# Mixer queries: relu and exp parts of the feature map multiplied separately by the key-value sums

### Which function is being tuned?

```python
q = (x @ Wq).reshape(N, L, H, D)          # N = 1, L = 6250, H = 8, D = 32
Q = jax.nn.elu(q) + 1.0                   # relu(q) + exp(min(q, 0))
K = jax.nn.elu(k) + 1.0
KV = jnp.einsum('nshd,nshv->nhdv', K, v)
Z = 1.0 / (jnp.einsum('nlhd,nhd->nlh', Q, K.sum(axis=1)) + ATT_EPS)
msg = jnp.einsum('nlhd,nhdv,nlh->nlhv', Q, KV, Z) * L
msg = _layernorm(msg.reshape(N, L, C) @ Wm, g1, b1)
h = jax.nn.relu(jnp.concatenate([x, msg], axis=-1) @ W1) @ W2
return x + _layernorm(h, g2, b2)
...
x = x + gnn(xn, ...) + mix(xn[None], ...)[0]
```

### What was edited?

Since min(exp(q), 1) = exp(min(q, 0)) = exp(-relu(-q)), ScalarE now computes relu(-q) into `QE`, relu(q) into `QT`, waits for the first of these, and then takes exp of -`QE` in place. The sum of the two parts is no longer formed: TensorE multiplies both `QT` and `QE` with `KVX` and accumulates the two products in the same bank. VectorE's step and its place in `DVE_AT` are gone, and ScalarE releases TensorE itself.

```diff
-DVE_AT = (2, 4, 8, 11)
+DVE_AT = (4, 8, 11)
...
                     for c in range(CC):
-                        ins = TE.matmul(bank[b][:, c * (P + HC):(c + 1) * (P + HC)], lhsT=QT[:, c, i * P:(i + 1) * P], rhs=KVX[:, c, :],
-                                        start=True, stop=True)
+                        to = bank[b][:, c * (P + HC):(c + 1) * (P + HC)]
+                        TE.matmul(to, lhsT=QT[:, c, i * P:(i + 1) * P], rhs=KVX[:, c, :], start=True, stop=False)
+                        ins = TE.matmul(to, lhsT=QE[:, c, i * P:(i + 1) * P], rhs=KVX[:, c, :], start=False, stop=True)
                     ins.then_inc(full[b], 1)
...
                     both = bank[b][:, 0:CC * w].rearrange("p (c n) -> p c n", c=CC)
-                    A.activation(QE[:, :, 0:w], both, ACT.Exp)
+                    A.activation(QE[:, :, 0:w], both, ACT.Relu, scale=-1.0)
                     A.activation(QT[:, :, 0:w], both, ACT.Relu).then_inc(empty[b], 1)
+                    A.wait_ge(empty[b], k)
+                    A.activation(QE[:, :, 0:w], QE[:, :, 0:w], ACT.Exp, scale=-1.0).then_inc(q_elu, 1)
...
             until = half_steps()
-            elu, ap, nrm, bas = DVE_AT
+            ap, nrm, bas = DVE_AT
...
                 if g < MG:
-                    yield from until(g, elu)
+                    yield from until(g, ap)
                     n = len(mtiles(g))
-                    w = n * P
-                    b, k = psum.at("wq", g)
-                    V.wait_ge(empty[b], k)
-                    V.scalar_tensor_tensor(out=QT[:, :, 0:w], in0=QE[:, :, 0:w], scalar=1.0, in1=QT[:, :, 0:w],
-                                           op0=ALU.min, op1=ALU.add).then_inc(q_elu, 1)
-                if g < MG:
-                    yield from until(g, ap)
                     halves = []
```

### Where does the old version spend its time?

The page is one execution under the profiler, slowest core; times in us unless marked ns, Lnnn a source line. Parts: engine busy times, 40 slices in busy tenths (PEclk is TensorE's granted clock), DMA queues, the critical chain, the costliest instruction groups (busy, mean ns, idle before and its releaser), DMA issues.

```text
span 2468.4 us, 37644 instructions
## 1 busy us (share of the span) xinstructions
PE 2001.9 (81%) x10414; PEld 1494.5 (61%) x10414; DVE 1664.5 (67%) x4120; ACT 1463.7 (59%) x4981; POOL 1182.7 (48%) x1207
## 2 busy tenths in 40 slices
PE   6999998985888887887887888888888774823999
PEld 5865555543666666666766667666667653611666
DVE  8957765552778877787877878778887774636111
ACT  6845554552567776777776667767777664620222
POOL 0033334326565665565655556566566613661231
PEclk9999999997899999999998989999999986965999
DMA  5868879997788888788887878888888718851120
GB/s 182 306 233 323 323 303 281 351 380 231 236 258 258 277 267 254 245 259 254 269 257 242 267 231 272 259 260 267 259 266 263 249 64 249 278 181 28 41 62 30
DMA packets 271666, 587.06 MB, mean 238 GB/s; under 512 B 45058, under 2 KB 185672, under 8 KB 264802
## 3 DMA queue, kind: packets, MB, share of 16 engines
q0 software_dynamic: 93936, 387.70, 46.9%
q1 hardware_dynamic: 177522, 196.94, 25.3%
HBM read 407.93 MB, written 176.99 MB: 237 GB/s over the span
## 4 chain that ended last, share of the span: by engine, by line
PE 48%; DVE 19%; issue 11%; ACT 9%; another core or an unknown queue 8%; DVEq 2%; DMA 2%; POOL 0%; SPq 0%; POOLq 0%; ACTq 0%
PE bank L962 8%; PE bank L781 7%; ACT arena L1329 6%; PE bank L946 5%; PE bank L1130 4%; PE bank L1119 4%; PE bank L760 4%; DVE arena L1933 3%; DVE arena L2026 3%; PE bank L927 2%; DVE arena L1943 2%; PE bank L629 2%; PE bank L842 2%; DVE arena L1990 2%
## 5 line engine op out<-in xcount | busy, mean ns | idle before, releaser
L2317 POOL DMA_INDIRECT arena<-table,arena x880 | 865.8, 984 | 572.1 <-PE bank L962 242.3
L1329 ACT ACTIVATE arena<-arena 128x64 f32<-128x64 f32 x3448 | 840.9, 340 | 0.0
L962 PE MATMUL bank<-arena 128*128 128x260 f32 x1760 | 476.4, 410 | 131.0 <-issue 71.7
L962 PEld LDWEIGHTS bank<-arena 128*128 128x128 f32 x1760 | 331.4, 199 | 236.1 <-issue 160.6
L1933 DVE TENSOR_TENSOR arena<-bank,arena 128x512 f32<-128x512 f32 x440 | 301.5, 686 | 207.5 <-remote 164.2
L946 PE MATMUL bank<-arena 128*128 128x256 bf16 x2640 | 346.1, 281 | 22.1 <-issue 13.8
L946 PEld LDWEIGHTS bank<-arena 128*128 128x128 bf16 x2640 | 265.4, 101 | 88.9 <-issue 17.6
L1943 DVE TENSOR_REDUCE arena<-arena 128x16 f32<-128x1024 f32 x220 | 267.8, 1217 | 17.2
L781 PE MATMUL bank<-arena 64*128 64x512 f32 x832 | 213.0, 627 | 20.0 <-DVE arena L1675 11.6
L2026 DVE TENSOR_TENSOR arena<-arena,bank 128x260 f32 x440 | 184.5, 419 | 37.5 <-remote 24.2
L1213 ACT COPY arena<-bank 128x512 f32<-128x512 f32 x260 | 149.1, 595 | 93.2 <-PE bank L781 80.7
(11 more groups left out here) (316 smaller groups left out, 3026.6 us busy)
## 6 DMA issues: line engine op xcount, KB each, us to landing
arena<-q_parts SPq DMA_DIRECT2D x440, 192.0 KB
arena<-chunk_rel SPq DMA_DIRECT2D x220, 128.0 KB
arena<-table,arena POOLq DMA_INDIRECT x880
node_rows<-arena SPq DMA_DIRECT2D x24, 512.0 KB, 7.5
xl_and_sum<-arena SPq DMA_DIRECT2D x8, 1536.0 KB
arena<-in_x SPq DMA_DIRECT2D x12, 512.0 KB, 7.7
xn<-arena SPq DMA_DIRECT2D x12, 512.0 KB, 8.7
xT<-arena SPq DMA_DIRECT2D x12, 512.0 KB, 8.2
```

What stands on the lines that cost most here:

```text
L962: ins = TE.matmul(bank[b][:, 0:AW], lhsT=so[p % 2][:, c % 2, j, :], rhs=values_of(c, j), start=j == 0, stop=j == HALF - 1)
L1329: ins = A.activation(seg, seg, ACT.Copy, scale=rows[:, C + h:C + h + 1])
L2317: G.indirect_dma_start(rows_of_pair(p, i % 2 * HALF + j), None, d_tab_rows[0:N * R, :], bass.IndirectOffsetOnAxis(ap=idxE[:, g, j, c:c + 1 ...
```

### What were the times without the change?

| | |
|---|---|
| median of 3 runs | 2461.71 us (2453.8 to 2467.7) |
| profiled execution, its own time | 2469.62 us |
| its span in the trace | 2468.4 us |
| TensorE matmul busy | 2001.9 us, 81% |
| VectorE busy | 1664.5 us, 67% |
| ScalarE busy | 1463.7 us, 59% |
| GpSimd busy | 1182.7 us, 48% |
| mean granted TensorE clock | 0.923 |

### What was predicted before the run?

No single engine was taken to bound the edge loop, where engines run in lockstep; +12.5, +1.5, -3 and -12 us summed to about -1 us, and with a slight lean to the fast side gave 2459 us, range 2441 to 2478.

### Faster or slower?

The edit hardly moved the run time (+0.42%).

The kernel after the change takes 2471.61 us (median of 30 runs, 2459.97 to 2491.02) against 2461.76 us (30 runs, 2450.65 to 2483.0) for the kernel before: ratio 1.0042, 95% interval 1.0024 to 1.0061. It is slower by 10 us, a small difference that is nevertheless clear of its uncertainty. Single executions of either kernel differ among themselves by more than that, so a trace tells here where waits lie, and only the timed runs tell whether the kernel is faster. A ratio in this text is an estimate of its own, without the few executions that lay over 1.5 per cent above the fastest of their kernel, and it differs by up to 0.1 per cent (2.5 us) from the quotient of the medians printed beside it.

What follows compares the result with a forecast made beforehand.

Steps and rivals of the forecast that it cites:

- lean to the fast side: Edge loop: relieved VectorE empties product banks earlier and asks for the next rows sooner; a slight lean, no separate size.
- minus 12 us for TensorE's wait ahead of the product: Ahead of L873, TensorE waits about 14 us in all for VectorE's sum; most should go, say 12 us.
- minus 3 us for VectorE's 17 us of work: VectorE's sum, 0.69 us a group, 17 us, is removed; weighted by its 19% chain share, -3 us.
- the strongest way to the other side: TensorE paces the loop, its 26 us shows whole, the wait moves to the next scatter: 2482 us; slower had chance 0.21.
- TensorE's product: plus 12.5 us, of 26 us of work: Eight more matmul records a group, about 1.1 us in each of 24.5 groups; 26 us at 48% chain share.
- ScalarE's third pass: plus 1.5 us: A third pass a group on ScalarE, at most 0.60 us, 15 us; at 9% chain share, +1.5 us.

### Why was the prediction wrong?

The forecast was 2459 us, of which the sum of its terms gives about 1 us of gain and a lean to the fast side the rest; the kernel became 10 us slower (ratio 1.0042, 1.0024 to 1.0061). The time lies within the stated range and within half a per cent, but on the other side.

**The main cause.** The gains that were to pay for the second product did not come. With VectorE's sum removed and nothing added, the kernel was forecast 15 us faster and was not faster in either of two measurements of 12 runs each (1.0032, 0.9998 to 1.0065; 1.0028, 0.9997 to 1.0060). The price did come: the change puts about 22 us of matmuls on TensorE, and with the product made twice and nothing else changed, the kernel took 0.58 per cent longer (0.36 to 0.81), 14 us; with it made four times 0.91 per cent (0.64 to 1.17). One price of about 9 us a product fits both.

**The step that failed: minus 12 us for TensorE's wait ahead of the product and minus 3 us for VectorE's 17 us of work.** The work and the wait went from the trace as said: with the sum removed alone, TensorE's idle time ahead of the product fell from 16.8 to 3.2 us, and to 4.6 us in a second trace. The time did not fall with them. The prediction weighted the engines' work by their shares of the chain but counted this wait in full as time of the kernel, although the product is followed by a sum by target that itself waits for other engines (131.0 us before, 134.8 and 136.6 us with the sum removed). That the gain is missing is shown by the timed runs. Where it went is not shown: from the first sum by target to the last, TensorE was idle for 225.3 us before and for 223.4, 214.2 and 226.8 us in three kernels without the sum (the last with ScalarE's third pass), and single executions of one kernel differ by as much. The prediction named such a move of the wait to the next scatter as the strongest way to the other side; it joined to it the whole 26 us of TensorE, and so priced it at 2482 us, too dear by 10. (By its own terms, plus 26 and plus 1.5 less 3, it would have come to about 2486.)

The Trainium skill says, in "Perfetto Trace Analysis", section "Optimization Strategies", that when the matmul engine is idle waiting for others, the engines that block the critical path are the ones to optimize. VectorE was the engine named in TensorE's wait ahead of the product (10.5 of 16.8 us), and relieving it made the kernel no faster. So a wait that names an engine does not yet put that engine on the critical path here.

**TensorE's product: plus 12.5 us, of 26 us of work.** The work was 22 us (0.90 us for the eight added records of a group; the first eight show 1.17 us because the span of a batch counts the tail of its last matmul). Its price was 14 us (9 to 20) when added to the kernel before, about 9 us if the runs with one and with three added products are read together, and 3.5 us, not clear of zero, where the sum had already gone. The term had the right sign, and its size lies within what was measured. It alone, with no gains set against it, gives 2461.7 + 12.5 = 2474 us, close to the 2471.6 measured; as the price and the removal's own effect are each known only to several us, this closeness is partly luck.

**ScalarE's third pass: plus 1.5 us.** It took 0.63 us a group, 15.6 us in all. Three passes added to the kernel before, with the delay they put on TensorE, cost 14 us together, 4.8 us for one (6.7 at the interval's upper end); beside a kernel with both products and no third pass, the change was 2.8 us quicker, with intervals that overlap. No cost of it was seen. That TensorE reaches the product later than ScalarE ends its passes was right for most groups: the idle time ahead of the product was 8.8 us over the span in one trace and 6.3 in another, beside 16.8 before.

**The lean to the fast side**, that a relieved VectorE would empty banks and ask for rows earlier, was not borne out: VectorE's idle time ahead of its product with the gathered rows was 207.5 us before and 224.2, 218.5 and 206.7 us in the three kernels without the sum.

**What stays open.** The mean of the two measurements with the sum removed is 1.0030; if both are taken as independent, its interval is about 1.0007 to 1.0053 (half-widths of 0.33 and 0.31 per cent, combined), so the removal may itself cost a few us. How the 10 us divide between this and the product is therefore not settled: the product's price is 3.5 to 14 us, depending on what it is added to.

One rival bears on this and was not tested: the granted TensorE clock. Its mean was 0.921 in the 24 executions with the sum removed, beside 0.924 in 63 of before; it was 0.924 again in the 12 in which the product was also made twice, and 0.928 in the 9 with the product four times and the sum kept. Among the executions of before on each of three chips, 0.01 of clock goes with 10 to 22 us of time. By that, an estimate from these rows, 2 to 5 us of the missing gain go with the lower clock, and a part of an added product's price may be hidden by a higher one. Whether the clock is the cause or follows from longer waits, no run separates.

### What carries over to other kernels?

In a loop in which several engines wait for one another, price a removal by taking it away alone and timing it; the wait that vanishes from one line of the profile is not yet a gain. Nor can one trace of each kernel settle it where executions differ by more than the effect, and a fixed stretch of time is no measure, as it holds more work in a quicker execution: in one such stretch two executions of the same kernel showed 244.9 and 233.3 us of idle TensorE. Adding work to the busiest engine in exchange for relief of a less busy one needs that relief to be proven first. The price of more of some work says little of the gain from less: three added VectorE passes cost 10 us each, while the one that was removed gave nothing.

### What was not expected of the hardware?

- Accumulating a second product into the same bank showed no extra time: sixteen records of 128x132 in f32 ran in 1.80 us with changing stationary tiles, 0.11 us each, with no gap between L874 and L875 in the timeline.
- ScalarE's exp from the arena to the arena took 632 ns for 128x512 in f32, where the exp that read the bank in the kernel before took 600 ns. The in-place pass needs the result of the first of the two passes ahead of it, and in the code it waits for the signal of the second, the one directly ahead; yet the idle time before it was 0.8 us in all 25 groups together.
- The granted clock did not fall with the added matmuls: 0.924 as a mean over the executions of before and over those of the change, and 0.928 with each product made four times. With work taken from VectorE alone it was lower, 0.921.
